# First attention: the maxima jobs of a step, one and two instead of two and one

### What is the reference?

```python
x = x + _layernorm(attn(_layernorm(x)))      # x: (2, 1024, 128), 16 heads of 8
scores = jnp.einsum('bhqd,bhkd->bhqk', q, k) * scale
causal = jnp.tril(jnp.ones((t, t), dtype=bool))
scores = jnp.where(causal[None, None], scores, -jnp.inf)
att = jax.nn.softmax(scores, axis=-1)
y = jnp.einsum('bhqk,bhkd->bhqd', att, v)
```

### What was edited?

In every group but the first, a step's jobs were split with the larger half behind the first pair of scores: three jobs as two and one, two as one and one, one as one and none. Now the last two stand behind the second pair: three as one and two, two as none and two, one as none and one. The second attention keeps the old split, and so does group 0 of the first, whose branch stands above the changed line. The order of the jobs among themselves, and their number, stay the same.

```diff
@@ -134,6 +134,8 @@
             jobs = own + ahead
             return jobs[:(len(jobs) + 1) // 2], jobs[(len(jobs) + 1) // 2:]
         jobs = [(n + ahead, jj) for ahead, jj in self.beside[i] if n + ahead < NG]
+        if self.causal:
+            return jobs[:max(0, len(jobs) - 2)], jobs[max(0, len(jobs) - 2):]
         return jobs[:(len(jobs) + 1) // 2], jobs[(len(jobs) + 1) // 2:]
```

### What did one profiled run look like?

How to read it: one execution, slowest core, us unless ns; L and a number is a source line. 1 busy time by engine, 2 the same in 40 slices (tenths; PEclk the granted TensorE clock), 3 DMA queues, 4 the chain that set the end, 5 groups by cost and what they waited for, 6 DMA issues and landing times.

```text
span 851.5 us, 17402 instructions
## 1 busy us (share of the span) xinstructions
PE 711.7 (84%) x6973; PEld 279.6 (33%) x6973; DVE 683.3 (80%) x1183; ACT 579.3 (68%) x1129; POOL 138.0 (16%) x279
## 2 busy tenths in 40 slices
PE   4956999999999875878676999999999999997276
PEld 4522234334333342433331222222222222234266
DVE  5595877797778555777689999999999999875864
ACT  1242577777777756756644989999999898886160
POOL 6222100000000224233142000000000000023140
PEclk9975799999999997989976999999999999999586
DMA  9690011011100000000742010101011000000001
GB/s 280 221 237 27 3 40 41 20 25 40 41 4 3 3 1 1 0 1 1 215 108 86 3 40 3 40 3 39 12 31 40 2 3 3 2 3 2 1 1 49
DMA packets 25548, 35.66 MB, mean 42 GB/s; under 512 B 5705, under 2 KB 12580, under 8 KB 25124
## 3 DMA queue, kind: packets, MB, share of 16 engines
q1 hardware_dynamic: 25468, 34.55, 15.0%
HBM read 20.52 MB, written 14.02 MB: 41 GB/s over the span
## 4 chain that ended last, share of the span: by engine, by line
PE 44%; DVE 34%; ACT 9%; issue 5%; DMA 4%; POOL 3%; SPq 1%; POOLq 0%; DVEq 0%; ACTq 0%
PE ps L1498 15%; DVE nmax L1123 13%; PE ps L1467 10%; DVE nmax_far L1123 10%; PE ps L1438 6%; ACT probs L846 4%; PE ps L1407 1%; ACT OS L835 1%; DVE nmax_far L1126 1%; DVE bn L1010 1%; DMA TK<-stack 1%; DMA X<-x_in 1%; PE ps L1522 1%; PE ps L1571 1%; PE ps L1480 1%
## 5 line engine op out<-in xcount | busy, mean ns | idle before, releaser
L846 ACT ACTIVATE probs<-ps 128x512 f32<-128x512 f32 (+1 forms) x832 | 438.0, 579 | 122.4 <-PE ps L1467 69.5
L1123 DVE TENSOR_REDUCE nmax<-ps 128x2 f32<-128x1024 f32 (+1 forms) x224 | 265.7, 1198 | 15.1 <-PE ps L1438 12.1
L1498 PE MATMUL ps<-probs,Vx 128*9 128x256 f32 x3328 | 250.9, 377 | 9.8 <-ACT OS L835 7.6
L1123 DVE TENSOR_REDUCE nmax_far<-ps 128x2 f32<-128x1024 f32 (+1 forms) x160 | 190.4, 1190 | 8.9 <-PE ps L1438 6.3
L1438 PE MATMUL ps<-TK,TQ 48*128 48x512 bf16 (+3 forms) x896 | 164.4, 379 | 33.0 <-DVE nmax L1123 14.8
L1467 PE MATMUL ps<-TQ,TK 51*128 51x512 bf16 (+3 forms) x896 | 161.7, 369 | 9.5 <-DMA TQ<-nmaxd 4.0
L1467 PEld LDWEIGHTS ps<-TQ,TK 51*128 51x128 bf16 x896 | 41.3, 93 | 172.1 <-ACT probs L846 149.3
L1498 PEld LDWEIGHTS ps<-probs,Vx 128*9 128x9 f32 x3328 | 51.8, 88 | 125.7 <-issue 64.7
L627 POOL TENSOR_TENSOR nmax<-nmax,zeros 128x16 bf16<-128x16 f32 x32 | 7.1, 221 | 473.7 <-DVE nmax L1131 411.0
L1438 PEld LDWEIGHTS ps<-TK,TQ 48*128 48x128 bf16 x896 | 43.6, 96 | 74.4 <-DVE nmax L1123 34.3
L1447 PE MATMUL ps<-half_bf 64*128 64x128 bf16 (+2 forms) x384 | 29.1, 230 | 0.0
(11 more groups left out here) (240 smaller groups left out, 797.3 us busy)
## 6 DMA issues: line engine op xcount, KB each, us to landing
stack<-arena SPq DMA_DIRECT2D x8, 768.0 KB, 4.2
TQ<-stack SPq DMA_DIRECT2D x32, 192.0 KB, 3.6
TK<-stack SPq DMA_DIRECT2D x32, 192.0 KB, 4.5
stack<-arena SPq DMA_DIRECT2D x8, 512.0 KB, 4.6
stack<-arena SPq DMA_DIRECT2D x8, 256.0 KB, 2.4
arena<-down_in SPq DMA_DIRECT2D x1, 1536.0 KB, 7.2
X<-x_in SPq DMA_DIRECT2D x2, 512.0 KB, 6.4
TMP<-rope_in SPq DMA_DIRECT2D x1, 1024.0 KB, 10.5
```

The costliest lines, as they stand in the source:

```text
L846: act.activation(probs[:, s % 2, j, 0:width], ps[:, second_bank(L, n, s, j), 0:width], ACT.Exp, scale=SCALE).then_inc(exps, 1)
L1123: dve.tensor_reduce(dst[:, :, pairs[0]], ps[:, at:at + 2, 0:keys], AX.X, ALU.max, negate=True)\
L1498: ins = pe.matmul(ps[32 * j:32 * j + VW, VALUE_BANK, q0:q1], Vx[:, n, kt, j, :], probs[:, s % 2, j, off:off + q1 - q0], start=(first and p ...
```

### How long did it take before?

| | before |
|---|---|
| median of 3 runs | 853.49 us |
| profiled execution: time | 853.25 us |
| profiled execution: span | 851.5 us |
| TensorE matmul busy (PE) | 711.7 us, 84% |
| VectorE busy (DVE) | 683.3 us, 80% |
| ScalarE busy (ACT) | 579.3 us, 68% |
| GpSimd busy (POOL) | 138.0 us, 16% |
| chain that ended last | PE 44%, DVE 34%, ACT 9%, issue 5% |
| granted TensorE clock, 100 to 320 us | 1.00 |

### Did it help?

New time over old: 1.0117, so slower.

The kernel after takes 864.42 us (median of 18 runs, 856.32 to 869.34) against 853.73 us before (median of 18 runs, 848.07 to 856.9). The ratio is 1.0117, with a 95% interval of 1.0095 to 1.014: slower by some 10 us. One run of the 18, disturbed (869.34 us), is left out of the ratio. The profiled execution after took 863.62 us, with a span of 861.8 us.

What follows compares the result with a forecast made beforehand. VectorE was taken to set the pace from step 3 to step 7 of a group. Six groups at 0.65 + 0.15 us gave 4.8 us, taken as 4.3, for 857.8 us, range 852.8 to 862.0.

Steps and rivals of the forecast that it cites:

- The direction: Whole kernel: slower by over 0.2%, chance 0.64; within 0.2%, 0.20; faster by over 0.2%, 0.16.
- the first mechanism: Step 5: VectorE stands still about 0.65 us a group, its job waiting behind second scores that need the first exponential.
- a mirror image of the old and should give little: VectorE has work either way: Steps with three maxima, between steps 3 and 7: the new order gives little; ScalarE's four exponentials fit beside VectorE's work.
- The second failed term: Steps 0 to 2: TensorE idles between first and second scores, late behind them: 0.1 to 0.2 us a group.
- part may be hidden: Sum over six groups: 4.8 us taken as 4.3 us, since part of it may be hidden.
- The way to the other side: Each group ends 0.6 us earlier as ScalarE gets ahead, giving 849.9 us; faster by over 0.2%: chance 0.16.

### Why was the prediction right in direction and too small?

The main cause: in a group of the first attention, either VectorE or TensorE sets the pace at each step, and the maxima jobs that were moved behind the second scores had been what that engine worked on while its other inputs were not ready. A group of ten steps took 28.05 us before and 29.63 us after; six groups make 9.5 us of a loss of about 10 us (853.73 to 864.42 us, ratio 1.0117, 1.0095 to 1.014). The forecast was 857.8 us, with 862.0 us as its upper end.

**The direction and the first mechanism were right.** The forecast held that in step 5, whose two jobs both go behind the second scores, VectorE would run dry for about 0.65 us, because those scores wait for the first exponential, and that no later wait would take it up. VectorE stood still for 0.75 us: the second scores started 0.66 us after the exponentials began, not the 0.54 us reckoned. With this step's split changed alone, a group took 28.80 us, 0.76 us more. With both jobs of the step behind the first scores instead, it took 28.15 us, with no gap. So what costs is the late first job: a split equally uneven the other way, which gives VectorE its job early, costs 0.11 us. Step 5 is the largest single part, nearly half of the 1.58 us.

**The first step of the prediction that failed is that steps with three maxima are "a mirror image of the old and should give little: VectorE has work either way".** With it, steps 3 to 7 were priced at nothing apart from step 5. In step 4 VectorE had no work for 0.20 us. In steps 4 and 1 TensorE starts a new half of the queries: the product with the values goes into a bank that still holds the output of the half before, until ScalarE has copied it out. Before, two jobs stood ahead of that product in step 4 and filled the wait; with one job TensorE stood still 0.27 us, the job behind it reached VectorE late, and the transpose of the finished output behind waited 0.32 us for VectorE. Changed alone, step 4 costs 0.31 us a group, 1.9 us over six groups. For steps 3, 6 and 7 the forecast held: with the split changed in all the steps of three jobs, each of the three was within 0.04 us of before.

**The second failed term is a size, and it missed by more.** The forecast had TensorE idle between the first and second scores of steps 0 to 2, for 0.1 to 0.2 us a group. That mechanism was right, but it came to 0.62 us, 3.7 us over six groups instead of 0.9:
- Step 0 has no values to multiply between its first and second scores, only jobs, since the step before it is a narrow one whose product is taken in one part, behind the second scores. With one job in place of two, TensorE waited 0.39 us for the first exponential. Changed alone, the step costs 0.33 us a group. In the Trainium skill, the page "PSUM — Partial Sum Buffer", section "Engine vs sequencer instructions", says that matmuls start and complete in program order; the trace agrees, for the next job, which needed no exponential, was not begun in these 0.39 us.
- Steps 1 and 2 cost 0.29 us: with all the steps of one or two jobs changed (1, 2 and 5) a group took 29.10 us, 1.05 us more than before, of which step 5 is 0.76 us. In the trace of that run 0.26 us of it is in step 1, where no job is left behind the first scores and the product with the values waits 0.37 us for ScalarE's copy; step 2 is as long as before. Neither was changed alone.

With the split changed in all five steps of three jobs a group took 28.66 us, 0.61 us more, which steps 0 and 4 alone account for (0.64 us). Step 3 shows why the pace matters. There, too, no values stand between the two pairs of scores, and TensorE waits longer than in step 0, in the trace after:

```profile
237.07 0.39 PE L1469 MATMUL ps<-TQ,TK 51*128 51x512 bf16 x2 [0.43 <-ACT probs L848]
```

But VectorE had a reduction under way and took the next one without a gap, and the step is only 0.04 us longer.

**The sum.** The forecast's terms gave 0.8 us a group, where 1.58 us were lost. Read singly, the effects come to 0.76 us in step 5, 0.31 us in step 4 and 0.62 us in steps 0 to 2, 1.69 us in all, so 0.11 us is lost only once when they come together. The forecast took off 0.5 us in all because "part may be hidden"; that is near the 0.7 us which this makes over six groups, but it was a guess, and the gap of step 5 itself was not hidden at all.

**The way to the other side did not open.** The forecast's rival was that ScalarE would get ahead once the second scores no longer stood behind a job that waits for VectorE. In steps 6 and 7, where this happens, step 7 is 0.04 us shorter, and no group ends earlier: from the first reduction of step 6 on VectorE works without a gap, and the six reductions of these steps start over 5.40 us before and after alike.

About 0.8 us of the 10.4 us between the two profiled executions lie outside the first attention. They are the sum of differences both ways, in parts that no edit touches, and this cause does not account for them.

### What carries over to other kernels?

A filler job that is handed out evenly does two things: it keeps the engine that takes it fed, and it fills the waits of the engine that makes it. Before moving one, list for every step what else the maker could do at the place it leaves, above all in the steps that differ from the rest (the first of a half, where a bank must first be copied out, or one with no second kind of work), and mark when the taker runs dry. A split that looks like a mirror by its counts is one only where both halves of the step wait for the same things, or where the engine that sets the pace keeps its work all the same, as VectorE did in step 3.

### What was not expected of the hardware?

The stage between the two attentions, which no edit touches, varied by more than most effects measured here. From the last reciprocal of the first attention to the first of the second (us of the span, from the traces) it took 174.93 us before (309.64 to 484.57) and 175.16 us after (317.93 to 493.09), but 179.31 us (313.37 to 492.68) with the split changed in the steps of one or two jobs, and 178.96 us with it changed in step 5 alone; in the eight traces it lay between 174.65 and 179.31 us. Busy time of each engine, mean granted clock, share and rate of DMA in that stretch, first before, then with the split changed in the steps of one or two jobs:

```profile
309.60:484.60 175.00, 131.76 (x669) 54.20 (x668) 136.19 (x280) 108.22 (x212) 52.37 (x80) 0.85 0.17 51
```

```profile
313.40:492.70 179.30, 135.64 (x662) 56.80 (x668) 136.25 (x280) 108.30 (x212) 52.31 (x80) 0.82 0.17 49
```

VectorE, ScalarE and GpSimd did the same work in the same time, and only TensorE took longer, at a mean granted clock of 0.82 in place of 0.85 (1.00 being 2.4 GHz). In the steady groups of the first attention the granted clock was 1.00, and there the length of a group repeated within 0.02 us in one trace. So an effect of 0.1 to 0.3 us a group is read from the trace with ease, while whole times of the kernel before lay between 848.07 and 859.72 us.
